# Two-layer attention on eight cores: new order of projections, folds and constants at the start; other banks and halved quotients in the tail

## The edit

At the start: TensorE runs the query and key projections of layer 1 ahead of the matmuls of the folds, in another order for the first pair (first half of q, first half of k, then the second halves). The folds get their subtraction from the matmul itself, through eight more rows of `sel` and of `masked`, and are copied by ScalarE; VectorE's two sums are gone. `consts` is loaded in two parts, the first 22 columns (biases and selectors) by ScalarE's queue, the rest later by SyncE's. The bias product moves behind the value projections of layer 0. Warm matmuls go from 20 + 8 + 12 to 26 at the very start. GpSimd masks the second pair's queries ahead of its first split.

In the tail: the last maxima and the outputs of layer 1 move in TensorE's order, the second scores of layer 0 go to banks of their own in part, VectorE copies the second turned maxima, the quotients of the first pair are made in two halves with the output projection begun after the first, and the last output projection is cut at 320 columns instead of 256.

```diff
-WARM_FIRST, WARM_THEN = 20, 8
-KEEP = 12
-
-
-C_ONES = 20
+WARM = 26
...
         SCORES = [ST[0], PR[0], ST[1], PR[1]]
+        SCORES0 = [SCORES, [SN[0], PV[0], ST[0], PR[0]]]
         Q0 = PV[1]
         VALUES1 = PV[0]
-        VALUES0 = [SN, PR]
-        LOW_O = [SN[1], PR[1]]
+        VALUES0 = [[ST[1], PR[1]], [SN[0], ST[0]]]
+        LOW_O = [PR[1], ST[0]]
         TURNED0 = [ST[0], SN[1]]
-        OUT1 = [PV[1], PV[0]]
-        OUT0 = [[ST[0], ST[0]], [ST[1], PV[1]]]
+        OUT1 = [PV[1], SN[1]]
+        OUT0 = [[PR[0], PR[0]], [ST[1], PV[0]]]
+        CUTS = [(0, HALF, H), (0, HALF + S, H)]
+        PIECES = 2, 1
...
-            sp.dma_start(consts_sb[:], consts).then_inc(ld_consts, 16)
             sp.dma_start(folds_sb[:], folds).then_inc(ld_fold, 16)
             sp.dma_start(lora_a_sb[:], lora_a).then_inc(ld_a, 16)
             sp.dma_start(cT_sb[:], cT).then_inc(ld_c, 16)
             sp.dma_start(cn_sb[:, 1], cn[P:2 * P]).then_inc(ld_cn[1], 16)
             sp.dma_start(wkv_sb[:], wkv).then_inc(ld_wkv, 16)
+            sp.dma_start(consts_sb[:, C_ONES:], consts[:, C_ONES:]).then_inc(ld_weights1, 16)
...
             def project_qk1(j):
 
-                if j:
-                    pe.wait_ge(ac_q1, 1)
-                    pe.wait_ge(ac_k1, 1)
-                for m in range(2):
+                for m, e in ((0, 0), (0, 1), (1, 0), (1, 1)) if j else ((0, 0), (1, 0), (0, 1), (1, 1)):
                     bank = (PR, PV)[m]
-                    for e in range(2):
-                        for n in range(2):
-                            for half in range(2):
-                                g = 2 * half + (n ^ e)
-                                last = mm(bank[e][g * QD:(g + 1) * QD, 0:QUAD],
-                                          w1_sb[half_rows(n), m, (2 * half + n) * QD:(2 * half + n + 1) * QD],
-                                          cn_sb[half_rows(n), j, e * QUAD:(e + 1) * QUAD], **ONE_MM)
-                        last.then_inc(pe_qk1, 1)
+                    if j and e == 0:
+                        pe.wait_ge((ac_q1, ac_k1)[m], 1)
+                    for n in range(2):
+                        for half in range(2):
+                            g = 2 * half + (n ^ e)
+                            last = mm(bank[e][g * QD:(g + 1) * QD, 0:QUAD],
+                                      w1_sb[half_rows(n), m, (2 * half + n) * QD:(2 * half + n + 1) * QD],
+                                      cn_sb[half_rows(n), j, e * QUAD:(e + 1) * QUAD], **ONE_MM)
+                    last.then_inc(pe_qk1, 1)
...
             def scores0(j):
 
                 unit = ST0_UNITS[j]
-                pe.wait_ge(ac_ex, unit)
-                pe.wait_ge(ac_mt, 3 + j)
-                pe.wait_ge(ac_q0, 2)
+                if j == 0:
+                    pe.wait_ge(ac_ex, unit)
+                    pe.wait_ge(ac_mt, 3)
+                    pe.wait_ge(ac_q0, 2)
+                else:
+                    pe.wait_ge(ac_odd1, 4)
+                    pe.wait_ge(ac_ex, ST0_UNITS[0] + 2)
+                    pe.wait_ge(dv_mt0, 1)
                 tiles = [(i, slice(i * QD, (i + 1) * QD)) for i in range(UNITS0)]
                 for b in range(2):
                     for i, rows in tiles:
-                        mm(SCORES[i][:, b * 256:(b + 1) * 256], kb0[rows, 2 * j + b].rearrange("p g t -> p (g t)"),
+                        mm(SCORES0[j][i][:, b * 256:(b + 1) * 256], kb0[rows, 2 * j + b].rearrange("p g t -> p (g t)"),
                            q0[rows, 2 * j + b].rearrange("p r q -> p (r q)"), start=(b == 0), stop=False)
                 for i, rows in tiles:
-                    mm(SCORES[i][:], pick0_sb[rows], mT0[rows, j, :], start=False, stop=True).then_inc(pe_st, 1)
...
+            def outputs0(j, piece, rs):
+
+                cols = slice(CUTS[j][piece], CUTS[j][piece + 1]) if j else slice(0, H)
                 pe.wait_ge(ld_wo, 16)
                 pe.wait_ge(ld_bo, 16)
                 if j == 0:
-                    pe.wait_ge(ac_ex, ST0_UNITS[1] + UNITS0)
-                elif cols.start:
-                    pe.wait_ge(ac_y, 1)
-                o = OUT0[j][cols.start // HALF][:, cols]
-                for r in range(REP):
+                    pe.wait_ge(dv_n0, 2)
+                o = OUT0[j][piece][:, cols]
+                for r in rs:
                     mm(o, o0[:, j, r].rearrange("p b q -> p (b q)"), wo_sb[:, r, cols], start=(r == 0), stop=False)
-                pe.wait_ge(ac_low, 3 + j)
-                mm(o, low_o[:, j * P:(j + 1) * P], bo_sb[:, cols], start=False, stop=True).then_inc(pe_o0, 1)
+                if rs[-1] == REP - 1:
+                    pe.wait_ge(ac_low, 3 + j)
+                    mm(o, low_o[:, j * P:(j + 1) * P], bo_sb[:, cols], start=False, stop=True).then_inc(pe_o0, 1)
...
-            keep_warm(PR[0][:, 0:P], WARM_FIRST)
+            keep_warm(PR[0][:, 0:P], WARM)
 
             pe.wait_ge(ld_sel, 16)
             pe.wait_ge(dv_masked, 1)
             for n in range(2):
                 spread_masked(n)
-            for j in range(PAIRS):
-                place_masked(j)
-            keep_warm(PR[0][:, 0:P], WARM_THEN)
             pe.wait_ge(ld_w1, 16)
             pe.wait_ge(ld_cn[0], 16)
             project_qk1(0)
+            pe.wait_ge(ld_chunks, 16)
+            for j in range(PAIRS):
+                place_masked(j)
+            maxima1(0, 0)
             project_v1(0)
-            maxima1(0, 0)
-            pe.wait_ge(ld_consts, 16)
-            pe.wait_ge(dv_fold, 2)
-            mm(ST[1][:, 0:1], w1bias_sb, b1v_sb, **ONE_MM).then_inc(pe_bias, 1)
-            pe.wait_ge(dv_bias, 1)
-            keep_warm(ST[1][:, TOKENS:TOKENS + P], KEEP)
+            maxima1(0, 1)
             pe.wait_ge(ld_a, 16)
             pe.wait_ge(ld_c, 16)
+            pe.wait_ge(ac_fold, 2)
             low_rank(0, ST[1][:, 0:TOKENS], cT_sb)
-            maxima1(0, 1)
             pe.wait_ge(ld_cn[1], 16)
             project_qk1(1)
             maxima1(0, 2)
             project_v1(1)
-            maxima1(0, 3)
             pe.wait_ge(ld_wkv, 16)
             project_k0()
+            maxima1(0, 3)
+            project_v0(0)
             maxima1(1, 0)
-            project_v0(0)
             project_v0(1)
-            maxima1(1, 1)
+            pe.wait_ge(ld_weights1, 16)
+            mm(PR[0][:, TOKENS:TOKENS + 1], w1bias_sb, b1v_sb, **ONE_MM).then_inc(pe_bias, 1)
             pe.wait_ge(ld_x, 16)
             low_rank(1, ST[1][:, TOKENS:2 * TOKENS], xT_sb)
+            maxima1(1, 1)
             turn_maxima1(0)
             project_q0(0)
             scores1(0, 0)
@@ -666,27 +673,28 @@
             maxima0(1, 0)
             project_q0(3)
             values1(1, 0)
+            maxima0(0, 1)
             scores1(1, 1)
-            maxima0(0, 1)
-            values1(1, 1)
+            outputs1(0, 0)
             maxima0(1, 1)
             turn_maxima0(0)
-            outputs1(0, 0)
+            values1(1, 1)
             scores0(0)
             turn_maxima0(1)
             outputs1(0, 1)
             scores0(1)
+            outputs1(1, 0)
             values0(0, 0)
             values0(0, 1)
-            outputs1(1, 0)
-            outputs1(1, 1)
             values0(1, 0)
             values0(1, 1)
+            outputs1(1, 1)
+            outputs0(0, 0, (0, 1))
             low_rank_out(0)
-            outputs0(0, slice(0, H))
+            outputs0(0, 0, (2, 3))
             low_rank_out(1)
-            outputs0(1, slice(0, HALF))
-            outputs0(1, slice(HALF, H))
+            outputs0(1, 0, range(REP))
+            outputs0(1, 1, range(REP))
...
+            def copy_fold(j):
+
+                act.wait_ge(pe_fold, j + 1)
+                f(fold1[:, j].rearrange("p c t -> p (c t)"), ST[j][:], ACT.Copy).then_inc(ac_fold, 1)
...
             act.dma_start(mask_sb[:], mask).then_inc(ld_mask, 16)
-            act.dma_start(sel_sb[:], sel).then_inc(ld_sel, 16)
+            act.dma_start(sel_sb[:].rearrange("p a b -> p (a b)"), sel[:, 0:6 * P]).then_inc(ld_sel, 16)
+            act.dma_start(consts_sb[:, 0:C_ONES], consts[:, 0:C_ONES]).then_inc(ld_consts, 16)
+            act.dma_start(masked[N:], sel[N:, 6 * P:]).then_inc(ld_chunks, 16)
             act.wait_ge(po_half, 1)
             f(rstd[:, 0:1], minus_half[:], ACT.Exp).then_inc(ac_table, 1)
             copy_mask()
             act.wait_ge(ld_consts, 16)
             mask_q1_part(0)
             mask_q1_part(1)
+            copy_fold(0)
+            copy_fold(1)
             copy_q1(0)
             copy_k1(0)
+            copy_v1(0)
             high_low(1, low_c[:], ST[1][:, 0:TOKENS], LORA)
-            copy_v1(0)
             mask_q1(1)
             copy_q1(1)
             copy_v1(1)
+            copy_k1(1)
             mask_k0()
-            copy_k1(1)
             high_low(2, low_x[:], ST[1][:, TOKENS:2 * TOKENS], LORA)
             copy_maxima1(0)
-            exps(ST1_UNITS[0], SCALE1)
```

(148 more changed lines are left out.)

25 lines of the change are left out of this document (7 added, 18 removed).

## What the kernel has to compute

```python
# layer 0: x, ctx are (32, 64, 512)
lin = lambda x, W, A, B: x @ W + 2.0 * (x @ A @ B)
q = heads(lin(x, Wq, Aq, Bq), 32); k = heads(lin(ctx, Wk, Ak, Bk), 8); v = heads(lin(ctx, Wv, Av, Bv), 8)
k, v = repeat(k, 4), repeat(v, 4)
attn = softmax(q @ k.T / sqrt(16))
x = x + lin(merge(attn @ v), Wo, Ao, Bo)
# layer 1: channels are the 64 rows, T = 512 in 8 chunks of 64 columns
def proj(t, W, b): return (t.transpose(0, 2, 1) @ W.T + b).reshape(N, 8, 64, 8, 8)
qh, kh, vh = proj(ctx, Wq, bq), proj(ctx, Wk, bk), proj(ctx, Wv, bv)
scores = einsum('bnqhd,bnkhd->bnhqk', qh, kh) / sqrt(8) + where(mask > 0, 0, -1e9)
out = einsum('bnhqk,bnkhd->bnqhd', softmax(scores), vh).reshape(N, T, C) @ W_out.T + b_out
out = out.transpose(0, 2, 1) * mask + x
return (out - mean(out)) * rsqrt(var(out) + 1e-5)
```

## Where the time went without the edit

| | us |
|---|---|
| time, median of 3 | 80.92 (80.52 to 80.93) |
| the profiled execution | 81.23 |
| its spans, per core | 76.4 to 79.4 |
| span of core 0, whose rows are shown | 77.4, at a mean granted TensorE clock of 0.993 |

### Profiler output for the unedited kernel

One profiled execution on the slowest core, in us unless ns is written; L12 is line 12 of the kernel. 1 busy time (PEld: TensorE's weight loads), 2 busy tenths in 40 slices (PEclk: granted clock), 3 DMA queues, 4 the chain that ended last, 5 costly groups with the idle time before them and its releaser, 6 DMA issues.

```text
span 79.4 us, 2230 instructions; the slowest of 8 cores (76.4 to 79.4 us)
## 1 busy us (share of the span) xinstructions
PE 66.4 (84%) x938; PEld 45.7 (58%) x938; DVE 45.9 (58%) x84; ACT 34.2 (43%) x69; POOL 36.0 (45%) x63
## 2 busy tenths in 40 slices
PE   5689998495999799998999998894699969999400
PEld 5556585264869376876887775553735624388200
DVE  0233457959933920608975946499901999286650
ACT  1530840499460212775728699629555310010000
POOL 7989869400089980001570150554499390002020
PEclk9999999999999999999999999999759999999985
DMA  0979999999989300000000000000000000000303
GB/s 3 269 130 268 252 289 280 243 273 419 314 265 242 102 0 0 0 8 0 0 12 0 4 8 0 8 0 4 0 0 8 0 0 0 0 0 0 132 0 132
DMA packets 3994, 7.28 MB, mean 92 GB/s; under 512 B 392, under 2 KB 2316, under 8 KB 3856
## 3 DMA queue, kind: packets, MB, share of 16 engines
q1 hardware_dynamic: 3824, 7.00, 30.6%
q10 hardware_dynamic: 160, 0.15, 0.5%
HBM read 6.62 MB, written 0.52 MB: 90 GB/s over the span
## 4 chain that ended last, share of the span: by engine, by line
PE 61%; DVE 16%; issue 8%; DMA 4%; ACT 3%; POOL 2%; POOLq 1%; ACTq 1%; DVEq 0%
PE pv L430 10%; DVE m L975 5%; PE st L598 5%; PE pv L550 4%; PE sn L451 4%; DMA sel_sb<-in_sel 4%; PE st L523 4%; PE st L564 3%; DVE kb1h L951 3%; PE st L378 3%; PE pr L415 2%; PE pr L405 2%; DVE rec L1001 2%; PE pv L431 2%; PE pr L366 2%
## 5 line engine op out<-in xcount | busy, mean ns | idle before, releaser
L975 DVE TENSOR_REDUCE m<-sn 128x8 f32<-128x512 f32 x16 | 10.3, 684 | 7.9 <-PE sn L457 7.9
L777 ACT ACTIVATE pT<-st 128x512 f32<-128x512 f32 x12 | 7.2, 600 | 7.8 <-PE pr L529 4.5
L430 PE MATMUL pv<-xT_sb,wq_sb 128*128 128x256 f32 x32 | 7.9, 391 | 0.0
L842 POOL TENSOR_TENSOR qm<-q,consts_sb 128x1024 f32<-128x1024 f32 x4 | 7.6, 1911 | 0.8 <-ACT q L713 0.8
L302 POOL CAST m1p<-m 128x64 bf16<-128x64 f32 x2 | 0.7, 328 | 15.0 <-DVE m L975 15.0
L777 ACT ACTIVATE pT<-pr 128x512 f32<-128x512 f32 x12 | 7.2, 604 | 0.0
L983 DVE TENSOR_REDUCE m<-sn 128x8 f32<-128x512 f32 x8 | 5.1, 682 | 3.0 <-PE sn L472 3.0
L951 DVE SCALAR_TENSOR_TENSOR kb1h<-pv,consts_sb 128x1024 fp32r<-128x1024 f32 x4 | 5.1, 1280 | 2.5 <-PE pv L366 2.5
L430 PEld LDWEIGHTS pv<-xT_sb,wq_sb 128*128 128x128 f32 x32 | 5.8, 189 | 1.2 <-issue 0.2
L598 PE MATMUL st<-wo_sb,o 128*128 128x512 f32 (+1 forms) x16 | 5.7, 499 | 0.0
L898 POOL TENSOR_TENSOR rstd<-vare,minus_half 128x1 f32<-128x1 f32 x2 | 1.1, 556 | 9.6 <-DVE vare L1042 9.6
(11 more groups left out here) (145 smaller groups left out, 155.1 us busy)
## 6 DMA issues: line engine op xcount, KB each, us to landing
wq_sb<-in_wq SPq DMA_DIRECT2D x2, 512.0 KB, 12.5
wo_sb<-in_wo SPq DMA_DIRECT2D x1, 1024.0 KB, 15.5
cn_sb<-in_cn SPq DMA_DIRECT2D x2, 256.0 KB, 5.7
cT_sb<-in_cT SPq DMA_DIRECT2D x1, 512.0 KB, 7.6
wkv_sb<-in_wkv SPq DMA_DIRECT2D x1, 512.0 KB, 9.2
xT_sb<-in_xT SPq DMA_DIRECT2D x1, 512.0 KB, 9.6
lora_b_sb<-in_lora_b SPq DMA_DIRECT2D x2, 256.0 KB, 12.7
xn_sb<-in_xn SPq DMA_DIRECT2D x2, 256.0 KB, 12.7
```

The costliest lines, as they stand in the source:

```text
L430: mm(o, wq_sb[:, k, r, :], xT_sb[:, k, :], start=(r % 2 == 0 and k == 0), stop=False)
L777: f(pT[:, unit % RING], SCORES[unit % 4][:], ACT.Exp, scale=scale).then_inc(ac_ex, 1)
L842: g.tensor_tensor(dst, src.unsqueeze(2).to_broadcast(shape), sel.unsqueeze(1).unsqueeze(3).to_broadcast(shape), ALU.mult).then_inc(done, 1)
L975: v.tensor_reduce(m1[:, j, :, s, :, 2 * two:2 * two + 2].rearrange("p a n c -> p c a n"), SN[s][:].rearrange("p (c a n t) -> p c a n t", c ...
```

## Timing with the edit

New time over old: 0.9388, so faster.

| | before | changed |
|---|---|---|
| time, median, first measurement | 80.78 us (80.52 to 80.93) | 75.96 us (75.52 to 83.22) |
| ratio, first measurement | | 0.9388, 95% interval 0.9329 to 0.9447 |
| time, median, second measurement | 79.41 us (78.90 to 81.24) | 75.14 us (74.86 to 76.12) |
| ratio, second measurement | | 0.946, 95% interval 0.9413 to 0.9508 |
| the profiled execution | 81.23 us | 75.52 us |

The changed kernel is 4.3 to 4.8 us faster by the medians. The kernel before takes either 78.9 to 79.6 or 80.5 to 81.5 us. The first ratio compares with executions of the upper group; against those of the lower group the changed kernel of the second measurement is 4.1 us faster.

What follows compares the result with a forecast made beforehand. The prediction took TensorE to bound most of the span, waiting at both ends. Terms 4.0 + 1.3 + 0.6 + 1.0 = 6.9 us, less 0.9 for new waits, gave 80.9 - 6.0 = 74.9 us, range 73.1 to 77.6.

Steps and rivals of the forecast that it cites:

- Last maxima moved ahead of scores and values: Tail: closes part of TensorE's gap from 47.89 to 50.72 us, about 1.3 us after paying for the moved matmuls.
- Second scores of layer 0 behind two exponentials instead of four: Tail: they start 1.6 us sooner than 55.86, but only about 0.6 us reaches the first reciprocal at 59.23.
- Halved quotients: Tail: the output projection, which ends at 67.56 us, starts some 1 us sooner.
- The start: Kernel's head: TensorE's later work comes about 4.0 us sooner, and most of that survives the packed middle.
- ScalarE's copy of the first pair's k: Start, core 0: expected near 10.5 us instead of 14.56; it frees the banks for the second pair's projections.
- The first key block: Start: expected near 6.3 us, with the first maxima near 9 us instead of 12.06.
- Projecting k's first half second: Start: with the folds off VectorE and the bias later, expected to bring the first key block near 6.3 us.
- the strongest way to end slower: Start: without twenty warm matmuls TensorE's early pace lasts until about 20 us, eating 4 us or more; 81.6 us; slower 0.06.
- The 0.9 us taken off for new waits: Deduction from the 6.9 us sum, mainly for ScalarE with folds and copied values ahead of the last exponentials.

## Afterwards

### Why the prediction was right, and where its terms were wrong

The forecast was 74.9 us, range 73.1 to 77.6; the changed kernel took 75.96 us in one measurement and 75.14 in another.

**The main cause.** Most of the gain is waiting taken out of the tail. With the new tail alone the kernel needed 30.39 us instead of 32.03 from the first query projection of layer 0 to the first reciprocal, and 15.00 instead of 16.02 from there to the last store: 2.7 us, and the time fell from executions near 79 us to 76.65. The new start gives 1.45 us on the median core (that query projection starts at 25.22 instead of 26.67 us). Together 4.1 us per core; the measured 4.3 to 4.8 also hold what the old tail lost where a core's clock fell, and the spread of the cores, of which the slowest sets the time.

**Last maxima moved ahead of scores and values, forecast 1.3 us: right in size.** With the old order put back in the changed kernel, the stretch up to the first reciprocal took 31.68 us instead of 30.38, and the kernel 76.62 us instead of 75.14. On core 0 VectorE starts the last maxima 21.92 us behind that query projection instead of 23.22, and from there to the reciprocal it is 8.45 and 8.46 us. What went is not TensorE's wait for GpSimd's split of the maxima: that is 0.55 us in the changed kernel and 0.32 + 0.24 in the old order. It is a wait for exponentials: in the old order the last values of layer 1 stand right behind their scores and ahead of the last maxima, wait 0.31 us and take 1.81, and in the new one they take 1.10 without a wait, behind the maxima.

**Second scores of layer 0 behind two exponentials instead of four, forecast 0.6 us: about half.** With the old order of the maxima put back, all the rest of the new tail took 31.68 us up to the first reciprocal where the old tail took 32.03, so 0.35 us. On core 0 the second scores start 3.08 us behind the first ones there and 4.01 in the kernel before, 0.93 sooner; but the reciprocal comes 3.97 us behind them instead of 3.37, as matmuls of layer 1's outputs (0.67 us) now stand between the scores and the values, and 0.60 is given back. In the changed kernel TensorE still waits 0.34 us ahead of the second scores, which start at 51.38 us on core 0, for VectorE's copy of the maxima; that stands in VectorE's queue behind a reciprocal and a shuffle of layer 1 that end at 50.93. The two exponentials were not undone by themselves.

**Halved quotients, forecast 1.0 us: right.** With whole quotients the output projection starts 3.46 us behind the first reciprocal instead of 2.13, and the last stretch is 16.14 us instead of 15.01.

**The start, forecast 4.0 us: wrong, it gave 1.45.** This is the term that was mis-sized. The step that failed: ScalarE's copy of the first pair's k was to come 4 us sooner, and with it all of TensorE's later work. The copy did come sooner, at 10.33 us instead of 14.56 on core 0, but the second pair's projections, which it lets go, started at 13.76 instead of 15.39. TensorE had stood only 1.12 us for that copy in the kernel before, so no more was to be had from it. In the changed kernel TensorE has work without a gap from 10.43 to 13.76 us: the value projection, which the new order puts behind the first maxima, the second maxima, and a low-rank product. Of the 2.23 us by which core 0 reached the query projection of layer 0 sooner, 1.19 are the earlier first projection, 0.44 come between it and the second pair's, and 0.60 behind those. Three things kept it from being more:

- The first key block was expected at 6.3 us and came at 7.82 on core 0. The first projections started at 5.73, behind the mask's matmuls, which wait for `sel`. Its transfer took 3.38 us instead of 2.77, now with three times the bytes and with the constants behind it on the same queue. Which of the two made it longer was not separated. The transfer in the chain of waits, before and after:

```profile
1.33 2.77 DMA sel_sb<-in_sel
```
```profile
1.34 3.38 DMA sel_sb<-in_sel
```

- Projecting k's first half second, ahead of q's second half, was to give the key block sooner. It gave nothing: from the first projection matmul to the key block on VectorE it is 8.93 - 6.92 = 2.01 us before and 7.82 - 5.73 = 2.09 us after. The starts on TensorE show why. All of q's matmuls still start first and k's follow 0.86 us behind, before and after:

```profile
6.92 1.11 PE L366 MATMUL pr<-cn_sb,w_sb 64*32 64x256 f32 x16
7.78 1.10 PE L366 MATMUL pv<-cn_sb,w_sb 64*32 64x256 f32 x16
```
```profile
5.73 1.13 PE L371 MATMUL pr<-cn_sb,w_sb 64*32 64x256 f32 x16
6.59 1.13 PE L371 MATMUL pv<-cn_sb,w_sb 64*32 64x256 f32 x16
```

A matmul here uses a part of the array of 64 rows by 32 columns. By the program (`g = 2 * half + (n ^ e)`) the two halves of q use different parts, and k uses those of q's same half. So q's second half cost k nothing in the old order, and k's first half has to wait for q's first in either. The order was not undone alone; this rests on the two traces and the program.

- TensorE's early, slow pace lasted longer. The eight matmuls of the value projection took 1.45 to 2.08 us before, under 2 us on four cores, and 2.07 to 2.08 us on all eight cores after. The low-rank matmuls behind it took 0.64 us on all cores before, and up to 1.08 us on six of eight after; the second pair's projections were slow on half of the cores, until 13 to 15 us. On a core that was at full pace by 11 us, 14.45 us passed from the value projection to the query projection, on one that was slow until 15 us 15.86. So the pace took up to 1.4 us of the missing 2.5. The prediction named this as the strongest way to end slower; it came in part.

On two cores of the changed kernel, 1 and 3, the clock had been full and was lost again. Core 3 ran its first projections in 0.69 us, then stood 1.39 us for a load that the change added, and read half the clock until 14 us:

```profile
7.30 0.78 PE L403 MATMUL st<-masked,sel_sb 12*128 12x256 bf16 x4 [1.39 <-DMA masked<-in_sel]
```
```profile
6.00:8.00 2.00, 0.70 (x4) 0.29 (x4) 0.91 (x1) 0.91 (x3) 2.00 (x3) 0.90 0.96 300
8.00:10.00 2.00, 1.56 (x10) 1.04 (x10) 1.79 (x3) 2.00 (x6) 1.77 (x5) 0.50 0.96 285
12.00:14.00 2.00, 2.00 (x24) 0.68 (x30) 1.01 (x2) 1.32 (x4) 2.00 (x2) 0.50 0.88 284
14.00:16.00 2.00, 2.00 (x41) 1.05 (x42) 1.01 (x2) 1.39 (x3) 0.50 (x1) 0.89 0.97 233
```

What sets the time of the full pace is open. Six warm matmuls in the 0.6 us gap ahead of the first maxima left the value projection at 1.98 to 2.08 us on every core and the kernel at 75.61 us. Eleven ahead of the projections gave it the full pace (1.16 us) on five cores of eight, and delayed the rest: 76.73 us on another chip. In that kernel the median core reached the query projection at 24.90 us, as early as without the delay of 1.1 us, and the one core that had the full pace from its first projections on reached it at 22.66 us, 4.0 us ahead of the median before. That is one core, so it suggests, and does not show, that the 4.0 us of the forecast are what the new start gives at the full pace.

**The 0.9 us taken off for new waits** were meant for ScalarE and were not found there: on no core does TensorE wait more than 0.20 us at a time for ScalarE in the changed kernel. They stood in by luck for a part of the start's 2.5 us. There was more luck in the base: the forecast was counted down from 80.9 us, an execution with a lost clock, of which the next paragraph tells. Its terms add up to 6.9 us, the measured stretches to 4.1.

**What the prediction did not see.** In the old tail TensorE waits 1.41 us for the exponentials, on all eight cores, and on one core of eight in the kernel before, two of eight with the new start on the old tail, the granted clock then reads 0.54 to 0.61 for almost 4 us, about the lower of its two levels, 1.2 GHz. It costs 1.64 us on that core, and so in the time. With the new start alone this gave back what the start had gained: 79.03 us, no faster than the executions of the kernel before that kept the clock. In the new tail that wait is 0.34 us, and no core lost the clock there in seven profiles of kernels with the new banks, 56 cores. Filling the wait with warm matmuls in the old tail also went without a loss, in one profile; that is consistent with the wait as the cause and does not prove it, as six of eight cores kept the clock through the same wait.

### What to carry to other kernels

Don't issue matmuls right behind the ones whose results ScalarE must first turn into their inputs, when a reduction for VectorE could go between: this order alone gave 1.3 us here. Split the last elementwise work ahead of a long matmul so that the matmul can begin on the first half (1.1 us). An earlier start at the head of a kernel is not passed on one for one: ask how long TensorE stood for the thing that comes earlier (1.12 us here, not 4), look at which matmuls run at the slow pace, and look at every core, because the time is that of the slowest.

### What the runs showed of the hardware

TensorE's change from the slow to the full pace comes at another time on each core of one execution of one kernel. With eleven warm matmuls ahead of the projections, core 0 ran the value projection at 10.69 us in 1.16 us, core 2 the same at 11.42 us in 2.08 us. The column of the granted clock shows 1.00 in the stretches ahead of 13 us in either case; on a core that has not yet changed pace only the lengths of the matmuls tell. Where the clock has been full and falls, the column shows it, as the 0.50 from 8 to 14 us on core 3 of the changed kernel. The Trainium skill, "TensorE: Matmul & The Clock Gate", Part 1, says that a monitor with a window of its own, which does not start with the kernel, decides on the change, so that it varies from run to run with the same instructions. The cores agree with that rule.

The same page of the Trainium skill says that the engine goes back to the lower clock after standing idle. In the kernel before core 0 was busy for 0.59 of the 2 us from 54 to 56 and kept a granted clock of 1.00, while core 5, busy for 0.82, fell to 0.61. Both had stood for the same 1.41 us. So the trace agrees with that rule on one core of eight; what decides between them is not shown.

Matmuls on different parts of the array (64 rows by 32 columns here) do not wait for one another, and two groups on the same parts do, whatever stands between them in the program. Both halves of q started within 0.06 us (5.73 and 5.79 us on core 0), and k's first half, second in the program, 0.86 us behind. A first result can thus come late although its matmuls are issued early: at the slow pace the key block could start 2.0 to 2.1 us behind the first of the four groups of projections whether k was the second or the third of them. On core 1 of the changed kernel, whose first projections ran at the full pace, it was 1.22 us.
